# Eight-core transformer layer: row scaling ahead of residual centring on GpSimd, the fourth token block ahead of the fifth, and weights requested one at a time

## The chip, the cores and the metric

The kernel runs on the 8 cores of one Trainium2 chip, the same program on each core with its own 2048 rows of the input. The metric is device time in microseconds (us) of the slowest core. Each core has TensorE (PE, matrix multiply), VectorE (DVE), ScalarE (ACT), GpSimd (POOL) and SyncE (SP). Each engine runs its own instructions in order; engines wait for one another through counting semaphores.

## The reference

Per token row of 2048 values (2 x 8192 rows in all):

```
xn = (x - mean(x)) / sqrt(var(x) + 1e-5)
q, k, v = xn @ wq.T, xn @ wk.T, xn @ wv.T          # 16 heads of 128 each
scores = einsum('bshd,bstd->bsht', q, k)/sqrt(128)  # 16 x 16 per token, over heads
attn   = softmax(scores) applied to v, then @ wo.T
w_quant = ternary(weight), x_quant = round(xn * 127/max|xn|) clipped
ffn     = (x_quant @ w_quant.T) * scales
out     = x + attn + ffn
```

The rotation of q and k cancels inside one token's scores, so the kernel leaves it out. The attention runs within a token, between its 16 heads.

## The kernel before, in words

A core's 2048 rows are two halves of 1024. Work on TensorE is a list of 320 groups `GROUPS`; group n is one 128x512 output tile, 16 matmuls over the 2048-long contraction (`project`, L404). Ten stages follow one another, 32 groups each: `(0,SQ) (0,SK) (0,SV) (1,SQ) (1,SK) (1,SV) (0,SO) (0,SF) (1,SO) (1,SF)`; the first number is the half, SQ, SK and SV are the three projections, SO the output projection of the attention, SF the quantised product. A weight unit (128 x 2048) serves two groups and lies in one of five buffers `W`; GpSimd requests it (`w_load`, L842) as soon as the unit that used the buffer is done.

The attention of a half is spread over a later stage, one batch of 32 tokens in each of its 32 groups: half 0 over `(1,SQ)`, half 1 over `(0,SO)`. A group together with its batch is called a slot here. In slot s: TensorE forms the scores of batch s+2, turns batch s (`turn`, L456), mixes batch s-1 and projects; VectorE takes the row maxima of batch s+2 (L620), copies the turned batch s (L636) and takes the reciprocals of its sums (`row_scale`, L629); ScalarE takes four exponentials of batch s+2 (L793); GpSimd multiplies the exponentials of batch s+2 by the reciprocals (`norm`, L860), which `turn` of that batch waits for.

Stage `(0,SO)` carries a second strand. In slot s GpSimd subtracts the row means from the residual tile s (`centre_residual`, L874) into the single buffer `tb`; so it waits until VectorE has finished with tile s-1. In slot s VectorE adds the projection to residual tile s-1 (`o_out`, L673, one input from PSUM and one from SBUF) and quantises the centred tile s-1 in three instructions (`quantise_tile`: L648, two SBUF inputs; L651 and L653, one SBUF input each). Stage `(1,SO)` has `centre_residual`, `o_out` and `quantise_tile`, and no attention.

At the start the eight token blocks of half 0 (128 rows of x, 1 MB each) are requested by SyncE one after another into `KV`. For block a VectorE takes the moments (four L517, one L522), ScalarE the deviation (L736, L739), VectorE the shift (`shift`, L527), ScalarE normalises (L747), TensorE transposes in two halves of eight (L399), and VectorE and ScalarE each copy one half into `R` (`turned_tokens`, L532 and L752). TensorE transposes blocks 0 to 3, then runs group 0, block 4, group 1, block 5, group 2, block 6, group 3, block 7, group 4. Group 0 waits for the copies of blocks 0 to 3. The first five weight units are `W<-wq`, 1 MB each in HBM. In VectorE's start loop `shift(a-1)` stands behind the first moment instruction of block a, and the copy of block a-2 behind block a's moments; in ScalarE's, the copy of block a-1 stands behind the normalisation of block a.

Of the kernel before, what the change touches and what calls it, by code (L numbers as in the profile page):

```python
# [28 lines left out]
SQ, SK, SV, SF, SO = range(5)  # L29
# [73 lines left out]
def build_nc():  # L103
# [23 lines left out]
    def sem(name):  # L127
        return st.enter_context(nc.semaphore(name))
# [60 lines left out]
    d_x = [sem(f"d_x{i}") for i in range(8)]  # L189
# [323 lines left out]
    def vector_prog(e):  # L513
        def moments(a):
            e.wait_ge(d_x[a % 8], 16 * (a // 8 + 1))
            for c in range(4):
                e.bn_stats(stats[:, a % 4, c * 6:(c + 1) * 6],  # L517
                           xsub(a)[:, c * 512:(c + 1) * 512]).then_inc(v_st, 1)
                if c == 0 and 2 <= a < 8:
                    shift(a - 1)  # L520
            e.wait_ge(v_st, 5 * a + 4)
            e.bn_aggr(mv[:, a, :], stats[:, a % 4, :]).then_inc(v_st, 1)  # L522
# [154 lines left out]
        for a in range(10):  # L677
            if a < 8:
                moments(a)
            if a == 0 or a == 7:  # L680
                shift(a)
            if a >= 2:
                turned_tokens(a - 2)
            if a == 6:
                evict(1)
            if a == 8:
                evict(3)
# [45 lines left out]
    def scalar_prog(e):  # L733
        def deviation(a):
            e.wait_ge(v_st, 5 * a + 5)
            e.activation(rstd[:, a:a + 1], mv[:, a, 1:2], AF.Ln, bias=epsc[:]  # L736
                         ).then_inc(a_rs, 1)
            e.wait_ge(a_rs, 2 * a + 1)
            e.activation(rstd[:, a:a + 1], rstd[:, a:a + 1], AF.Exp, scale=-0.5  # L739
                         ).then_inc(a_rs, 1)  # L740

        def normalise(a):
            e.wait_ge(a_rs, 2 * a + 2)
            e.wait_ge(v_nm, a + 1)
            if a >= 3:
                e.wait_ge(p_xt, 2 * (a - 2))
            e.activation(xnb[a % 3], xsub(a), AF.Identity, bias=nmr[:, a:a + 1],  # L747
                         scale=rstd[:, a:a + 1]).then_inc(a_xn, 1)

        def turned_tokens(a):  # L750
            e.wait_ge(p_xt, 2 * a + 2)
            e.activation(R[0][:].rearrange("p (c n) -> p c n", n=HALF)[  # L752
                :, 8:16, a * 128:(a + 1) * 128],
                xbank[a % 2][1].rearrange("p (c n) -> p c n", n=128), AF.Copy
                ).then_inc(a_xt, 1)

        def normalise_fp32(a):
            if a < 8:
                e.wait_ge(a_xn, a + 1)
            else:  # L760
                e.wait_ge(a_rs, 2 * a + 2)
                e.wait_ge(v_nm, a + 1)
            e.activation(xsub(a), xsub(a), AF.Identity, bias=nmr[:, a:a + 1],
                         scale=rstd[:, a:a + 1]).then_inc(a_xf[a // 8], 1)

        def evict(n):
            h, stg_, ob, t = GROUPS[n]
            e.wait_ge(p_mm, n + 1)
            if stg_ == SK and ob == 0:
                if h == 0:  # L770
                    e.wait_ge(v_pk[1], 8)
                else:
                    e.wait_ge(p_av, NBATCH)
            if stg_ == SQ:
                e.activation(qk_out(h, stg_, ob, t), bank_view(n, stg_), AF.Copy,
                             scale=INV_SQRT_HD).then_inc(a_ev, 1)
            else:
                e.activation(qk_out(h, stg_, ob, t), bank_view(n, stg_), AF.Copy  # L778
                             ).then_inc(a_ev, 1)

        def exponent(h, b):
            n = h * NBATCH + b
            e.wait_ge(v_mx, n + 1)
            if n == 0:

                e.wait_ge(v_xn, 32)
                e.wait_ge(v_wa, 10)
            if n >= 3:
                e.wait_ge(p_tr, n - 2)
            if n >= 4:  # L790
                e.wait_ge(v_rs, n - 3)
            for j in range(4):
                m = e.activation(Abuf[b % 3][:, j * 128:(j + 1) * 128],  # L793
                                 sc[b % 2][:, j * 128:(j + 1) * 128], AF.Exp,
                                 bias=nmax[:, n % 4, j:j + 1],
                                 accum_out=sums[:, n % 4, j:j + 1])
            m.then_inc(a_exp, 1)

        def mixed(h, b):
            n = h * NBATCH + b  # L800
            e.wait_ge(p_av, n + 1)
            e.activation(  # L802
                QA[h][:, b * 512:(b + 1) * 512].rearrange("p (h g u) -> p g h u", h=H, u=8),
                av[:].rearrange("p (g h u) -> p g h u", h=H, u=8),
                AF.Copy).then_inc(a_av, 1)

        e.preload_act_table_set("natural_log_exp_and_others")
        e.wait_ge(g_init, 2)
        for a in range(9):
            if a < 8:  # L810
                deviation(a)
                normalise(a)
            if a >= 1:
                turned_tokens(a - 1)
            if a == 4:
                evict(0)
            if a == 6:
                evict(2)
            if a == 8:
                evict(4)  # L820
        normalise_fp32(0)
        for n, (h, stg_, ob, t) in enumerate(GROUPS):
            if n in PEAK0_AT and PEAK0_AT[n] + 1 < 8:
                normalise_fp32(PEAK0_AT[n] + 1)
            if n in MOM_AT:
                deviation(MOM_AT[n])
                normalise_fp32(MOM_AT[n])
            if stg_ == SV and ob == NOB - 1:
                exponent(h, t)
            if (h, stg_) in ATT_STAGE:  # L830
                ah, s = ATT_STAGE[h, stg_], 2 * ob + t
                if s + 2 < NBATCH:
                    exponent(ah, s + 2)
                if s >= 1:
                    mixed(ah, s - 1)
            if ON_ACT[n] and n not in (0, 2, 4):
                evict(n)
            if (h, stg_) in ATT_STAGE and ob == NOB - 1 and t == 1:
                mixed(ah, NBATCH - 1)

    def gpsimd_prog(e):
        def w_load(u):  # L842
            h, stg_ = STAGES[u // NOB]
            if u >= NW:
                e.wait_ge(p_mm, unit_done(u - NW))
            e.dma_start(out=W[u % NW][:], in_=w_in[stg_][u % NOB]  # L846
                        ).then_inc(d_w[u % NW], 16)
# [8 lines left out]
        def norm(h, b):  # L856
            n = h * NBATCH + b
            e.wait_ge(v_rs, n + 1)
            A = Abuf[b % 3].rearrange("p (j c) -> p j c", c=128)
            e.tensor_tensor(A, A, rsum[:, n % 4, :].unsqueeze(2).to_broadcast([128, 4, 128]),  # L860
                            ALU.mult).then_inc(g_norm, 1)

        def centre_residual(h, s):
            n = h * NBATCH + s
            e.wait_ge(d_xr[s % 4], 16 * (n // 4 + 1))
            if s == 0:
                e.wait_ge(d_BA, 32 + 16 * h)
            if h == 0 and s >= 1:
                e.wait_ge(v_xq, s)
            elif h == 1 and s < 2:  # L870
                e.wait_ge(g_y, NBATCH)
            elif h == 1:
                e.wait_ge(v_xq, n - 1)
            e.tensor_tensor(tb[s % 2 if h else 0], y_tile(s),  # L874
                            BA[:, (s % 2) * 512:(s % 2 + 1) * 512], ALU.add).then_inc(g_d, 1)
# [5 lines left out]

        e.memset(epsc[:], EPS).then_inc(g_init, 1)
        e.memset(ones, 1.0).then_inc(g_init, 1)
        e.wait_ge(d_x[2], 16)
        for u in range(NW):
            w_load(u)
        for n, (h, stg_, ob, t) in enumerate(GROUPS):
            if n in XN_AT:
                centre_tile(XN_AT[n])
            if stg_ == SV and ob == NOB - 1:  # L890
                norm(h, t)
            if stg_ == SO:
                centre_residual(h, 2 * ob + t)
            if (h, stg_) in ATT_STAGE:
                s = 2 * ob + t
                if s + 2 < NBATCH:
                    norm(ATT_STAGE[h, stg_], s + 2)
            if stg_ == SF:
                s = 2 * ob + t
                if s >= 1:  # L900
                    add_y(h, s - 1)
                if s == NBATCH - 1:
                    add_y(h, s)
            u = unit(h, stg_, ob)
            if n + 1 == unit_done(u) and u + NW < 160 and STAGES[(u + NW) // NOB][1] != SF:
                w_load(u + NW)
# [50 lines left out]
```

## Time and profile before

| | before |
|---|---|
| time, median of 3 runs | 1245.57 us (1242.75 to 1245.89) |
| time of the profiled execution | 1245.03 us |
| its span, slowest core (core 2) | 1243.2 us (cores 1238.1 to 1243.2) |
| mean granted TensorE clock | 0.998 to 1.000 of full speed |
| busy of the span: PE, DVE, ACT, POOL | 96%, 46%, 21%, 28% |
| PE busy in 0 to 55 us (start) | 29.35 of 55 |
| PE busy in 736 to 908 us (stage (0,SO) and its lead-in) | 160.61 of 172 |
| PE busy in 908 to 1243 us | 327.11 of 335 |

TensorE is busy nearly everywhere, so time can be gained only where it waits: at the start, in the two stages with attention, and at the seams of stages. A busy share alone does not tell what the wait hangs on; the rows below do.

### The profile page before, as it was taken

The page shows a single profiled execution, that of the slowest core. Times are in us where ns is not written, and L with a number is a line of the kernel's source. Part 1 is how long each engine was busy: PE and PEld are TensorE (multiplying, and loading weights), DVE is VectorE, ACT ScalarE, POOL GpSimd, SP SyncE. Part 2 cuts the span into 40 slices and gives each one's busy share as a digit, 9 for nine tenths or more (in the row PEclk, how much of TensorE's full clock was granted, in tenths as well). Part 3 has the DMA queues.
Part 4 walks back from the last instruction along what each step waited for, and adds up shares of the span by engine and source line. Part 5 has one row for each costly group of instructions (what it writes and reads, how often), then busy time and mean ns, then how long its engine had stood idle before and what let it go on. Part 6 is the DMA issues. An engine that isn't in the chain of part 4 may idle for free.

```text
span 1243.2 us, 18439 instructions; the slowest of 8 cores (1238.1 to 1243.2 us)
## 1 busy us (share of the span) xinstructions
PE 1190.3 (96%) x6232; PEld 575.2 (46%) x6338; DVE 567.9 (46%) x857; ACT 255.1 (21%) x748; POOL 352.8 (28%) x358
## 2 busy tenths in 40 slices
PE   2999999999999999999999999999999999999998
PEld 2444444444445555444444445555444444444443
DVE  6368312222436665643434216677632218984221
ACT  5555300000014545300000014433300000000000
POOL 1010012322323233111111114544433334543333
PEclk9999999999999999999999999999999999999999
DMA  9499555557987876899989754445354579643442
GB/s 266 95 226 242 104 108 114 124 115 171 189 167 176 161 176 132 177 224 180 203 174 199 154 101 103 103 103 119 102 158 144 159 147 241 127 136 119 146 159 76
DMA packets 64122, 190.14 MB, mean 153 GB/s; under 512 B 7584, under 2 KB 7712, under 8 KB 61984
## 3 DMA queue, kind: packets, MB, share of 16 engines
q0 software_dynamic: 18432, 67.12, 34.2%
q1 hardware_dynamic: 45600, 121.85, 31.8%
q8 instruction: 53, 0.87, 0.3%
q14 instruction: 37, 0.30, 0.1%
HBM read 230.85 MB, written 25.20 MB: 206 GB/s over the span
## 4 chain that ended last, share of the span: by engine, by line
PE 79%; issue 6%; DVE 5%; DMA 5%; POOL 3%; ACT 1%; SPq 0%; DVEq 0%; POOLq 0%; ACTq 0%
PE mm L427 76%; POOL G L860 2%; DMA KV<-x 2%; DVE G L648 2%; DMA BA<-wf 1%; DVE G L651 1%; DVE R L653 1%; DMA G<-xr 1%; POOL G L874 1%; DMA KV<-xr 1%; ACT G L793 1%; PE tr L466 0%; DMA G<-wf 0%; PE sc L450 0%; PE av L479 0%
## 5 line engine op out<-in xcount | busy, mean ns | idle before, releaser
L427 PE MATMUL mm<-R,W 128*128 128x512 bf16 x5029 | 1112.5, 380 | 13.5 <-ACT R L752 5.3
L427 PEld LDWEIGHTS mm<-R,W 128*128 128x128 bf16 x5120 | 498.0, 98 | 597.9 <-issue 13.8
L612 DVE CAST KV<-mm 128x512 bf16<-128x512 f32 x64 | 44.3, 691 | 254.7 <-PE mm L427 254.7
L665 DVE SCALAR_TENSOR_TENSOR G<-mm,wsc,S 128x512 f32<-128x512 f32 x64 | 48.1, 751 | 169.6 <-PE mm L427 169.3
L793 ACT ACTIVATE G<-sc,nmax 128x128 bf16<-128x128 f32 x256 | 90.7, 366 | 163.2 <-DVE nmax L620 152.8
L778 ACT ACTIVATE KV<-mm 128x512 bf16<-128x512 f32 x64 | 38.2, 597 | 385.2 <-PE mm L427 385.2
L874 POOL TENSOR_TENSOR G<-KV,BA 128x512 f32<-128x512 f32 x60 | 77.5, 1292 | 122.7 <-DVE R L653 109.5
L880 POOL TENSOR_TENSOR KV<-KV,G 128x512 f32<-128x512 f32 x60 | 75.9, 1266 | 120.0 <-DVE G L665 119.9
L860 POOL TENSOR_TENSOR G<-G,rsum 128x512 bf16<-128x512 bf16 x64 | 67.6, 1056 | 103.7 <-DVE rsum L629 103.7
L846 POOL DMA_DIRECT2D W<-wv x32 | 24.3, 759 | 169.7 <-PE mm L427 169.7
L846 POOL DMA_DIRECT2D W<-wk x32 | 22.0, 687 | 166.5 <-PE mm L427 166.5
L648 DVE TENSOR_TENSOR G<-G,BB 128x512 f32<-128x512 f32 x64 | 63.6, 993 | 0.0
L846 POOL DMA_DIRECT2D W<-wq x32 | 18.0, 565 | 132.5 <-PE mm L427 118.8
L793 ACT ACTIVATION_READ_ACCUMULATOR G<-sc,nmax 128x1 f32 x256 | 52.0, 203 | 0.0
L620 DVE TENSOR_REDUCE nmax<-sc 128x4 f32<-128x512 f32 x64 | 43.8, 685 | 10.4 <-PE sc L450 9.7
L629 DVE RECIPROCAL rsum<-sums 128x4 f32<-128x4 f32 x64 | 11.4, 178 | 80.9 <-ACT G L793 47.5
L563 DVE TENSOR_TENSOR R<-G,BB 128x512 bf16<-128x512 f32 x32 | 24.6, 776 | 49.4 <-POOL G L853 49.4
L517 DVE BATCH_NORM_STATS2 stats<-KV 128x6 f32<-128x512 f32 x64 | 40.0, 681 | 12.8 <-DMA KV<-x 12.8
L673 DVE TENSOR_TENSOR KV<-mm,KV 128x512 f32<-128x512 f32 x60 | 41.3, 689 | 6.8 <-POOL G L874 3.4
L636 DVE COPY G<-tr 128x1024 bf16<-128x1024 bf16 x64 | 43.6, 680 | 0.4 <-PE tr L469 0.4
L853 POOL TENSOR_TENSOR G<-G,BA 128x512 f32<-128x512 f32 x32 | 41.1, 1288 | 3.4 <-DMA G<-xr 2.9
L802 ACT ACTIVATE R<-av 128x512 bf16<-128x512 f32 x64 | 38.9, 608 | 13.7 <-PE av L479 13.7
(62 smaller groups left out, 570.7 us busy)
## 6 DMA issues: line engine op xcount, KB each, us to landing
G<-wf SPq DMA_DIRECT2D x37, 512.0 KB, 7.2
KV<-x SPq DMA_DIRECT2D x16, 1024.0 KB, 11.5
W<-wq POOLq DMA_DIRECT2D x32, 512.0 KB, 9.7
W<-wk POOLq DMA_DIRECT2D x32, 512.0 KB, 7.8
W<-wv POOLq DMA_DIRECT2D x32, 512.0 KB, 7.8
W<-wo POOLq DMA_DIRECT2D x32, 512.0 KB, 6.3
W<-wfq SPq DMA_DIRECT2D x32, 512.0 KB, 3.6
KV<-xr SPq DMA_DIRECT2D x60, 256.0 KB, 4.9
```

Of the source, the lines that this page charges most:

```text
L427: m = e.matmul(mm[n % 4][:], W[u % NW][:, c * 128:(c + 1) * 128], mov, start=(c == 0), stop=(c == KC - 1))
L612: e.tensor_copy(qk_out(h, stg_, ob, t), bank_view(n, stg_)).then_inc(v_ev, 1)
L620: e.tensor_reduce(nmax[:, n % 4, :], sc[b % 2][:].rearrange("p (j c) -> p j c", c=128), axis=AX.X, op=ALU.max, negate=True).then_inc(v_mx, 1)
L636: e.tensor_copy(ATV[b % 2], tr[:]).then_inc(v_tr, 1)
L648: e.tensor_tensor(buf, buf, BB[:, t * 512:(t + 1) * 512], ALU.mult).then_inc(v_dq, 1)
L665: e.scalar_tensor_tensor(tb[s % 2], mm[n % 4][:], wsc[:, 0:1], S[:, (s % 2) * 512:(s % 2 + 1) * 512], ALU.mult, ALU.mult).then_inc(v_ev, 1)
L673: e.tensor_tensor(y_tile(s), mm[n % 4][:], y_tile(s), ALU.add).then_inc(v_ev, 1)
L793: m = e.activation(Abuf[b % 3][:, j * 128:(j + 1) * 128], sc[b % 2][:, j * 128:(j + 1) * 128], AF.Exp, bias=nmax[:, n % 4, j:j + 1], accum ...
L846: e.dma_start(out=W[u % NW][:], in_=w_in[stg_][u % NOB]).then_inc(d_w[u % NW], 16)
L860: e.tensor_tensor(A, A, rsum[:, n % 4, :].unsqueeze(2).to_broadcast([128, 4, 128]), ALU.mult).then_inc(g_norm, 1)
L874: e.tensor_tensor(tb[s % 2 if h else 0], y_tile(s), BA[:, (s % 2) * 512:(s % 2 + 1) * 512], ALU.add).then_inc(g_d, 1)
L880: e.tensor_tensor(y_tile(s), y_tile(s), tb[s % 2], ALU.add).then_inc(g_y, 1)
```

## The change

Three edits. On GpSimd, in a slot that has both, `norm` of batch s+2 is issued ahead of `centre_residual` of tile s; only stage `(0,SO)` has both. At the start VectorE and ScalarE copy block 3 before they touch block 4, and the shift of block 3 moves from inside block 4's moments to ahead of them. The five first weight units, which all waited for token block 2, are requested singly, behind blocks 1, 3, 4, 5 and 6.

```diff
@@ vector_prog, moments(a)
-                if c == 0 and 2 <= a < 8:
+                if c == 0 and 2 <= a < 8 and a != 4:
                     shift(a - 1)
@@ vector_prog, start loop
-            if a == 0 or a == 7:
+            if a == 3:
+                turned_tokens(1)
+            if a in (0, 3, 7):
                 shift(a)
-            if a >= 2:
+            if a == 3:
+
+                turned_tokens(2)
+                turned_tokens(3)
+            elif a == 2 or a >= 6:
                 turned_tokens(a - 2)
@@ scalar_prog, start loop
+            if a == 4:
+                turned_tokens(3)
             if a < 8:
                 deviation(a)
                 normalise(a)
-            if a >= 1:
+            if a >= 1 and a != 4:
                 turned_tokens(a - 1)
@@ gpsimd_prog
-        e.wait_ge(d_x[2], 16)
         for u in range(NW):
+            e.wait_ge(d_x[(1, 3, 4, 5, 6)[u]], 16)
             w_load(u)
...
-            if stg_ == SO:
-                centre_residual(h, 2 * ob + t)
             if (h, stg_) in ATT_STAGE:
                 s = 2 * ob + t
                 if s + 2 < NBATCH:
                     norm(ATT_STAGE[h, stg_], s + 2)
+            if stg_ == SO:
+                centre_residual(h, 2 * ob + t)
```

GpSimd in the first slots of stage (0,SO), before (L860 is `norm`, L874 `centre_residual`, L846 a weight request):

```order
L846 DMA W<-wo 128x2048
L874 TENSOR_TENSOR G<-KV,BA 128x512
L860 TENSOR_TENSOR G<-G,rsum 128x512
L874 TENSOR_TENSOR G<-KV,BA 128x512
L860 TENSOR_TENSOR G<-G,rsum 128x512
```

And with the change (L868 is `norm`, L882 `centre_residual`, L854 a weight request):

```order
L854 DMA W<-wo 128x2048
L868 TENSOR_TENSOR G<-G,rsum 128x512
L882 TENSOR_TENSOR G<-KV,BA 128x512
L868 TENSOR_TENSOR G<-G,rsum 128x512
L882 TENSOR_TENSOR G<-KV,BA 128x512
```

Within a slot the two GpSimd operations have changed places; the weight request now follows the centring directly.

VectorE at the start, from the moments of block 3 on, before (L517 and L522 are moments, L527 a shift, L532 a copy of a transposed block):

```order
L522 BN_AGGR mv<-stats 128x2
L532 COPY R<-sc 128x8x128
L517 BN_STATS stats<-KV 128x6
L527 TENSOR_SCALAR nmr<-mv,cols 128x1
L517 BN_STATS stats<-KV 128x6 x3
L522 BN_AGGR mv<-stats 128x2
L532 COPY R<-tr 128x8x128
L517 BN_STATS stats<-KV 128x6
L527 TENSOR_SCALAR nmr<-mv,cols 128x1
L517 BN_STATS stats<-KV 128x6 x3
L522 BN_AGGR mv<-stats 128x2
L532 COPY R<-sc 128x8x128
```

And with the change:

```order
L522 BN_AGGR mv<-stats 128x2
L532 COPY R<-sc 128x8x128
L527 TENSOR_SCALAR nmr<-mv,cols 128x1
L532 COPY R<-tr 128x8x128
L532 COPY R<-sc 128x8x128
L517 BN_STATS stats<-KV 128x6 x4
L522 BN_AGGR mv<-stats 128x2
```

The copies of blocks 2 and 3 and the shift of block 3 now stand ahead of the moments of block 4; before, they stood behind the first arrival of block 4 (the shift), behind its moments (block 2) and behind those of block 5 (block 3).

## Rows read from the trace of the kernel before

**Rows 1.** The page, busy time: engine, us, share of the span, instructions.
```profile
PE 1190.3 (96%) x6232; PEld 575.2 (46%) x6338; DVE 567.9 (46%) x857; ACT 255.1 (21%) x748; POOL 352.8 (28%) x358
```
**Rows 2.** Waits of PE, 740 to 910 us: total, times, longest us.
```profile
PE tr L466 <- POOL G L860: 8.4, 25, 0.7
```
**Rows 3.** Waits of DVE, 740 to 910 us.
```profile
DVE rsum L629 <- POOL G L860: 33.4, 26, 1.3
DVE nmax L620 <- PE sc L450: 3.3, 2, 2.2
```
**Rows 4.** Timeline of a slot, 850 to 856 us: start, duration us, engine, operation.
```profile
850.64 0.68 DVE L620 TENSOR_REDUCE nmax<-sc 128x4 f32<-128x512 f32 x1
850.88 1.26 POOL L874 TENSOR_TENSOR G<-KV,BA 128x512 f32<-128x512 f32 x1 [2.22 <-DVE R L653]
852.12 1.03 POOL L860 TENSOR_TENSOR G<-G,rsum 128x512 bf16<-128x512 bf16 x1
852.82 0.21 ACT L793 ACTIVATION_READ_ACCUMULATOR G<-sc,nmax 128x1 f32 x1
853.21 0.18 DVE L629 RECIPROCAL rsum<-sums 128x4 f32<-128x4 f32 x1 [1.28 <-POOL G L860]
853.99 0.68 DVE L648 TENSOR_TENSOR G<-G,BB 128x512 f32<-128x512 f32 x1
855.65 0.68 DVE L620 TENSOR_REDUCE nmax<-sc 128x4 f32<-128x512 f32 x1
```
**Rows 5.** Timeline of DVE and POOL in slot 30, near 897 us.
```profile
897.18 1.04 POOL L860 TENSOR_TENSOR G<-G,rsum 128x512 bf16<-128x512 bf16 x1
897.33 0.69 DVE L673 TENSOR_TENSOR KV<-mm,KV 128x512 f32<-128x512 f32 x1 [0.92 <-POOL G L874]
897.93 0.83 DVE L648 TENSOR_TENSOR G<-G,BB 128x512 f32<-128x512 f32 x1
```
**Rows 6.** Timeline of DVE and POOL in stage (1,SO), near 1069 us.
```profile
1069.05 1.26 POOL L874 TENSOR_TENSOR G<-KV,BA 128x512 f32<-128x512 f32 x1 [1.26 <-DVE R L653]
1069.41 1.45 DVE L648 TENSOR_TENSOR G<-G,BB 128x512 f32<-128x512 f32 x1
```
**Rows 7.** Timeline near 745 us: the first norms of half 1.
```profile
745.09 0.17 DVE L629 RECIPROCAL rsum<-sums 128x4 f32<-128x4 f32 x1
745.40 1.04 POOL L860 TENSOR_TENSOR G<-G,rsum 128x512 bf16<-128x512 bf16 x1 [4.17 <-DVE rsum L629]
```
**Rows 8.** Timeline where stage (0,SF) begins.
```profile
904.18 3.40 PE L427 MATMUL mm<-R,W 128*128 128x512 bf16 x15 [1.19 <-DVE R L653]
```
**Rows 9.** Timeline of the start, 0 to 60 us.
```profile
11.31 2.47 DVE L517 BATCH_NORM_STATS2 stats<-KV 128x6 f32<-128x512 f32 x4 [0.81 <-DMA KV<-x]
14.40 0.69 DVE L517 BATCH_NORM_STATS2 stats<-KV 128x6 f32<-128x512 f32 x1 [0.25 <-DMA KV<-x]
14.93 2.81 POOL L846 DMA_DIRECT2D W<-wq  x5 [13.63 <-DMA KV<-x]
25.75 1.87 PE L399 MATMUL sc<-ident_s,G 128*128 128x128 bf16 x16 [2.15 <-ACT G L747]
28.41 0.69 DVE L517 BATCH_NORM_STATS2 stats<-KV 128x6 f32<-128x512 f32 x1 [2.17 <-DMA KV<-x]
31.36 1.00 ACT L752 ACTIVATE R<-sc 128x1024 bf16<-128x1024 bf16 x1
32.89 6.18 PE L427 MATMUL mm<-R,W 128*128 128x512 bf16 x15 [5.27 <-ACT R L752]
34.71 0.69 DVE L517 BATCH_NORM_STATS2 stats<-KV 128x6 f32<-128x512 f32 x1 [2.80 <-DMA KV<-x]
44.14 0.68 DVE L517 BATCH_NORM_STATS2 stats<-KV 128x6 f32<-128x512 f32 x1
```
**Rows 10.** The request of token block 7: its start us, and us to its landing.
```profile
L267 SPq DMA_DIRECT2D KV<-x x1: 667/667/667, 5.2 to 5.2; - x1
DMA to landing us min/median/max: 36.9/36.9/36.9
```

## The prediction

> **What bounds the kernel now.** I read the busy line first: TensorE works in 1190.3 us of the 1243.2 us span [rows 1], so every microsecond that can move is one of its waits. Then its waits by releaser in stage (0,SO), the one stage that the GpSimd swap touches: 8.4 us in 25 waits for `norm`, L860 [rows 2]. Read alone, that promises 8.4 us. The third view is the same stretch for VectorE, which asks whether TensorE's wait is the cause or the sign of a slower loop. VectorE waits for TensorE's scores twice only, 3.3 us in all, and otherwise for its reciprocals' input, 33.4 us in 26 waits [rows 3].
>
> The timeline of one slot says what that last wait is. VectorE takes row maxima at 850.64; ScalarE's fourth sum is read out at 852.82, done at 853.03; the reciprocals start at 853.21; `o_out` and L648 follow (853.99), the tile is finished, and the next row maxima start at 855.65 [rows 4]. That is 5.01 us a slot. The reciprocals are put down to `norm`, which ended 852.12 + 1.03 = 853.15, a moment later than ScalarE. But in the code they need only the norm of four batches earlier; what they need newly is the exponentials. So the stage runs at a loop through VectorE and ScalarE, row maxima, exponentials, reciprocals, `o_out`, quantising, in which neither TensorE nor `norm` has a part. TensorE's wait per slot (8.4 / 25 = 0.34 us) is its surplus: its own work needs about 5.01 - 0.34 = 4.67 us of a slot. And the stage ends with VectorE: TensorE starts (0,SF) at 904.18 after 1.19 us of waiting for L653, the last instruction of quantising [rows 8].
>
> Last, the timeline of the start: group 0 begins at 32.89 after a wait of 5.27 us for ScalarE's copy of block 3, which ran at 31.36, behind block 4's normalisation [rows 9].
>
> **Part 1, `norm` ahead of `centre_residual`.** Removed: a wait that is no bound, so 0 us from it. TensorE can run further ahead, and waits for VectorE's copy or at the seam to (0,SF) instead. Moved: `norm` no longer follows the centring (850.88 + 1.26 = 852.14, then 852.12 to 853.15) into the time when VectorE reads PSUM or idles; it starts as soon as its reciprocals are there. The step from reciprocals to norm, where GpSimd is free, is 745.40 - (745.09 + 0.17) = 0.14 us [rows 7]. So in the slot of rows 4 it would start at 853.21 + 0.18 + 0.14 = 853.53 and end at 853.53 + 1.03 = 854.56. That lies over `o_out` and over the start of L648 at 853.99.
>
> What does it cost VectorE to run beside a GpSimd tensor operation? In (1,SO) the centring runs 1069.05 to 1070.31, and L648, which has two SBUF inputs, takes 1.45 us from 1069.41 instead of 0.68: it ends at 1070.86, which is 0.55 behind GpSimd's end [rows 6]. The same for `norm`, bf16, in slot 30: norm ends 898.22, L648 takes 0.83 and ends 898.76, 0.54 behind; `o_out`, one input from PSUM, has its usual 0.69 under the same norm [rows 5]. So L648 is held until GpSimd is done, and then needs about 0.55. GpSimd's own operations keep their 1.03 and 1.26.
>
> The Trainium skill states this too ("GPSIMD Engine Reference", Key points: GpSimd shares SBUF interfaces with VectorE and contends with VectorE instructions that have two SBUF inputs or run in a 2-port mode; "Trainium Architecture — The Big Picture", What this means for kernel authors, calls the shared port pair "an exclusive lock"). It speaks against this edit. Rows 6 agree; a strict reading, the whole L648 behind the lock, would make each slot 0.57 us longer and the part 16.4 us.
>
> The price per slot: L648 would end at 854.56 + 0.55 = 855.11 instead of 853.99 + 0.68 = 854.67, so 0.44 us. All behind it (L651, L653, the next row maxima) moves by that. L651 and L653 start after norm has ended and are not held; the centring starts behind L653 as before and still covers only row maxima and copy. There are 29 slots with both a norm (0 to 29) and a quantised tile (1 to 31): 29 x 0.44 = 12.8 us. Slot 30 gets back the 0.83 - 0.68 = 0.15 us that rows 5 show. Sum +12.6 us. Cover: the 1.28 us that VectorE waits for exponentials lies ahead of the hold and doesn't absorb it, since the exponentials start only from its own row maxima. Bounds: from below 0 us, if norm came late enough that L648 is already running (it has 853.99 - 853.53 = 0.46 us in hand for that not to happen), or 29 x 0.15 = 4.4 us by slot 30's hold; from above 29 x (1.45 - 0.68) = 22.3 us by rows 6. I take 0.44, since it uses this norm's length and the end-to-end distance that two unlike overlaps share (0.54 and 0.55). GpSimd's weight request comes about 1.03 us earlier behind the centring; no one waits for it. What is behind the held L648 on VectorE is the next batch's maxima, and for these wait ScalarE, `norm` and TensorE. Nothing later gives the time back: (0,SF) starts when quantising ends and is TensorE's own work.
>
> **Part 2, the start.** With the copies of block 3 ahead of block 4's work, group 0 waits for TensorE's transposes of block 3, done at 25.75 + 1.87 = 27.62; ScalarE's copy then takes 1.00, and from copy start to first matmul before were 32.89 - 31.36 = 1.53 us. So group 0 could begin near 27.7 + 1.53 = 29.2, 3.7 us earlier [rows 9]. Against that, the first weight unit is now requested behind block 1 (11.31) and not block 2 (14.40), 3.1 us earlier, into the transfer of block 3. Blocks alone come 14.40 - 11.31 = 3.1 us apart, beside weights 34.71 - 28.41 = 6.3 us [rows 9], so half of the 3.1 us goes to the weights: blocks from 3 on come up to 1.55 us later. How much slack block 3 has no row shows, so I halve the 1.55: its chain slips by perhaps 0.8, and group 0 comes near 30.0, 2.9 us earlier.
>
> Does the rest follow? Block 4's moments now stand behind the copies, yet its transposes come only behind group 0's 6.18 us; that holds. Block 7 is the next limit: its request at 5.2 landed 36.9 us later, 42.1, and its first moment instruction ran at 44.14, behind VectorE's eviction of group 1 [rows 9, 10]. Behind that instruction stands the shift of block 6, then its transposes. If everything moved 2.9 us earlier, that instruction would be due at 41.2, before its data. With block 7 at 42.1 + 0 to 1.55, I take 42.9, it runs 44.14 - 42.9 = 1.2 us earlier, and the transposes of block 6, block 7 and group 4 with it. Sum -1.2 us. Bounds: -3.7 us if block 7 comes early (single requests leave more of the engines to x), +0.5 us if it comes after 44.14 and a weight unit with it. Requesting the units singly costs nothing else: three GpSimd waits in an idle engine; the units are needed one per 3.6 us or more from group 0 on.
>
> **Sum.** The profiled execution took 1245.03 us: 1245.0 + 12.6 - 1.2 = 1256.4 us. It stands 0.5 us under the median shown, within the spread of 3.1 us of the three runs, so I add nothing.
>
> **Rivals.** (A) TensorE's wait is the cause, and norm's earlier end removes it: 1245.0 - 8.4 - 1.2 = 1235.4 us, faster. Rows 2 speak for it; rows 3, rows 4 and the seam in rows 8 against it. (B) No hold at this place: GpSimd yields or starts late, so L648 keeps 0.68; the stage stays at 5.01 us a slot, and only the start counts: 1243.8 us, not slower. It decides at norm's start: later than L648's by 0.1 us is enough. Against it is the 0.46 us margin, and rows 5, where this very pair collided. (C) The start gains nothing or loses, since block 7 lands beyond 44.14: 1245.0 + 12.6 + 0.5 = 1258.1 us. For it: the weights take half. (D) Block 7 does not limit, and the start gains 3 us: 1254.6 us. (E) The change does not reach the loop, because TensorE is the bound in part of the stage: if ten slots had slack for the hold, 1256.4 - 4.4 = 1252.0 us. Against it: VectorE waited for scores only twice in the whole stretch [rows 3].
>
> **Chances.** Forecast 0.58; C 0.14, D 0.12, E 0.07, B 0.05, A 0.04. The forecast's own spread is 0.40 to 0.48 us a slot, so 1255 to 1258; with C, D, E and the 0.57 us of a strict hold (12.6 + 3.8 = 16.4) the range is 1251.5 to 1260.0. What a measurement can tell from no change is about 0.3%, 3.7 us. Faster is A, 0.04; within 0.3% is B with a little of E, 0.06; slower is the rest, 0.90.
>
> **What would show it.** In the profile after: the mean of L648 in stage (0,SO) near 1.12 us instead of 0.68; row maxima 5.45 us apart instead of 5.01; `norm` starting 0.14 us behind the reciprocals and ending before L651; TensorE's waits in the stage longer in total, by about 12 us, and no longer put down to `norm`; `o_out` still 0.69; group 0 near 30.0, the first moments of block 7 waiting for their DMA near 42.9. Wrong would be: L648 at 0.68 (then B), slots at or under 4.8 us (then A), L651 or L653 longer than they are now (then the hold reaches further than I say), or L517 of block 7 with no wait for data (then D).

## The result and the profile after

| | before | changed |
|---|---|---|
| median of the runs | 1245.09 us | 1260.58 us |
| ratio of the executions, 95% interval | | 1.0124 (1.0104 to 1.0144) |
| the same, timed once more beside other kernels | 1245.68 us | 1259.54 us, 1.0116 (1.0099 to 1.0132) |
| span of the profiled execution, slowest core | 1243.2 us (core 2) | 1258.3 us (core 0) |
| spans of the eight cores | 1238.1 to 1243.2, mean 1241.1 | 1251.9 to 1258.3, mean 1254.5 |

The kernel is 1.2% slower. One of its four executions took 1462.7 us with one die at a lower clock; the ratios and their intervals leave such executions out, and without it the median is 1260.2 us. I forecast slower, at 1256.4 us in a range to 1260.0; the measured 1260.6 us lies 4.2 us above the forecast and just outside the range. The mechanism in stage (0,SO) came as forecast. The gain that I forecast for the start did not come, and a third, small term was missing.

The busy line of the changed kernel's page (its slowest core, core 0), to hold against [rows 1]:

```profile
PE 1199.3 (95%) x6338; PEld 576.6 (46%) x6338; DVE 585.4 (47%) x857; ACT 255.4 (20%) x748; POOL 348.6 (28%) x358
```

Its waits of TensorE and of VectorE in 740 to 925 us, stage (0,SO), against [rows 2, 3] (what waits, for what: us in all, times, longest us; L868 is `norm`, L882 `centre_residual`):

```profile
PE av L479 <- ACT R L808: 19.2, 26, 1.0
PE mm L427 <- DVE R L653: 2.5, 1, 2.5
...
DVE rsum L629 <- ACT G L799: 38.1, 30, 1.3
DVE KV L673 <- POOL G L882: 3.3, 3, 1.5
DVE nmax L620 <- PE sc L450: 3.3, 2, 2.2
```

The 8.4 us that TensorE waited for `norm` [rows 2] are gone, every one of them. In their place stand 19.2 us of waiting for ScalarE's copy of the mixed batch, which follows the same exponentials. VectorE's wait before the reciprocals, put down to `norm` before [rows 3], is now put down to ScalarE and has kept its 1.3 us: `norm` had only ended a moment later. VectorE's busy time rose by 585.4 - 567.9 = 17.5 us, without one instruction more. L648 in this stage has 13.0 us of it (21.9 us before, 34.9 after, 32 instructions each), and that is the loss of the stage. Most of the rest is L648 in (1,SO), +2.9 us between these two cores, beside the centring.

The timeline of one slot of the changed kernel, core 0, against [rows 4]:

```profile
856.10 0.18 DVE L629 RECIPROCAL rsum<-sums 128x4 f32<-128x4 f32 x1 [1.28 <-ACT G L799]
856.27 0.69 DVE L673 TENSOR_TENSOR KV<-mm,KV 128x512 f32<-128x512 f32 x1
856.43 1.03 POOL L868 TENSOR_TENSOR G<-G,rsum 128x512 bf16<-128x512 bf16 x1 [0.87 <-DVE rsum L629]
856.88 1.14 DVE L648 TENSOR_TENSOR G<-G,BB 128x512 f32<-128x512 f32 x1
858.12 0.43 DVE L651 TENSOR_SCALAR G<-G 128x512 f32<-128x512 f32 x1
858.65 0.43 DVE L653 TENSOR_SCALAR R<-G 128x512 bf16<-128x512 f32 x1
858.99 0.68 DVE L620 TENSOR_REDUCE nmax<-sc 128x4 f32<-128x512 f32 x1
859.22 1.27 POOL L882 TENSOR_TENSOR G<-KV,BA 128x512 f32<-128x512 f32 x1 [1.76 <-DVE R L653]
...
864.45 0.68 DVE L620 TENSOR_REDUCE nmax<-sc 128x4 f32<-128x512 f32 x1
```

`Norm` starts 0.15 us behind the reciprocals and ends at 857.46. L648 takes 1.14 us and ends at 858.02, 0.56 behind `norm`. `O_out` (L673), under the same `norm`, keeps 0.69. Row maxima are 864.45 - 858.99 = 5.46 us apart instead of 5.01. Of the 31 intervals between the 32 row maxima of this half, the first three are as before, all 28 others are longer by 0.45 us, and so it is on each of the eight cores.

The start of the changed kernel, core 0, against [rows 9]: the moments that wait for data, the weight requests (L854) and TensorE's first groups.

```profile
12.03 0.69 POOL L854 DMA_DIRECT2D W<-wq  x1 [10.73 <-DMA KV<-x]
...
29.72 5.53 PE L427 MATMUL mm<-R,W 128*128 128x512 bf16 x16 [1.26 <-ACT R L758]
...
36.81 0.69 DVE L517 BATCH_NORM_STATS2 stats<-KV 128x6 f32<-128x512 f32 x1 [2.44 <-DMA KV<-x]
...
40.23 1.05 PE L399 MATMUL sc<-ident_s,G 128*128 128x128 bf16 x16 [0.63 <-ACT G L753]
...
44.32 0.69 DVE L517 BATCH_NORM_STATS2 stats<-KV 128x6 f32<-128x512 f32 x1 [3.42 <-DMA KV<-x]
47.74 1.01 PE L399 MATMUL tr<-ident_s,G 128*128 128x128 bf16 x8 [3.00 <-ACT G L753]
49.39 4.27 PE L427 MATMUL mm<-R,W 128*128 128x512 bf16 x16
```

Group 0 begins at 29.72, 3.2 us earlier than in [rows 9]. Then the blocks are missing: block 6 comes at 36.81 (before 34.71), block 7 at 44.32. The shift of block 5 stands behind block 6's first moment instruction and the shift of block 6 behind block 7's, so TensorE waits 0.63 us before it can transpose block 5, in front of group 2, and 3.00 us before it can transpose block 6, in front of group 3. Behind the long wait its clock is lower, as the stretches of core 0 show (columns: stretch, its length, busy us of PE, PEld, DVE, ACT, POOL, granted clock, DMA share, GB/s):

```profile
40.00:47.20 7.20, 4.51 (x32) 2.39 (x32) 3.68 (x8) 3.08 (x4) 0.00 (x0) 1.00 0.66 121
47.20:50.80 3.60, 3.06 (x20) 2.27 (x21) 1.46 (x4) 2.97 (x6) 0.00 (x0) 0.53 0.00 0
50.80:60.00 9.20, 9.20 (x56) 4.62 (x54) 1.32 (x3) 4.90 (x5) 0.00 (x0) 1.00 0.01 2
```

0.53 is nearly all at 1.2 GHz instead of 2.4, and group 3 takes 4.27 us instead of 3.62.

**Where the 15.1 us between the slowest cores went** (1258.3 - 1243.2), from the same instruction to the same instruction, core 0 after against core 2 before: start, to VectorE's copy of block 7, 54.38 - 53.10 = +1.3; from there to the first row maxima of half 1, -2.0 (a stretch that takes 682.2 to 684.2 us on the cores of the changed kernel and 683.0 to 686.0 before); row maxima of half 1, 166.1 - 153.4 = +12.7; from the last of them to (0,SF)'s first output, 17.6 - 17.2 = +0.4; (0,SF) and the first residual tiles of (1,SO), +1.4; the rest of (1,SO), +1.5, where the clock stood at 0.50 behind a wait of 3.3 us; the end -0.1. By the mean of eight cores: start +0.5, stage +12.7, seam to (0,SF) +1.0, all else -0.8.

### The profile page after: what moved, and what is told of

Same layout as the page of the kernel before. It is cut to its first block, busy times and chain, and to the rows that moved or that the text cites. A ratio compares the mean times of both kernels' runs of the same rounds, so it can differ in the third digit from the quotient of the medians.

```text
span 1258.3 us, 18549 instructions; the slowest of 8 cores (1251.9 to 1258.3 us)
## 1 busy us (share of the span) xinstructions
PE 1199.3 (95%) x6338; PEld 576.6 (46%) x6338; DVE 585.4 (47%) x857; ACT 255.4 (20%) x748; POOL 348.6 (28%) x358
## 4 chain that ended last, share of the span: by engine, by line
PE 80%; DVE 7%; DMA 4%; ACT 4%; issue 4%; DVEq 0%; SPq 0%; POOL 0%; ACTq 0%; POOLq 0%
PE mm L427 77%; ACT G L799 4%; DMA KV<-x 3%; DVE G L648 3%; DVE nmax L620 2%; DVE G L651 1%; DMA G<-xr 1%; PE tr L466 1%; PE sc L450 1%; PE sc L446 1%; PE tr L469 1%; PE av L479 1%; DMA G<-wf 0%; POOL G L882 0%; SPq L267 0%
## 5 line engine op out<-in xcount | busy, mean ns | idle before, releaser
L868 POOL TENSOR_TENSOR G<-G,rsum 128x512 bf16<-128x512 bf16 x64 | 67.6, 1056 | 140.0 <-DVE rsum L629 140.0
L882 POOL TENSOR_TENSOR G<-KV,BA 128x512 f32<-128x512 f32 x60 | 76.9, 1282 | 100.1 <-DVE R L653 85.6
L648 DVE TENSOR_TENSOR G<-G,BB 128x512 f32<-128x512 f32 x64 | 79.5, 1242 | 0.0
L854 POOL DMA_DIRECT2D W<-wv x32 | 24.4, 762 | 172.2 <-PE mm L427 172.2
L854 POOL DMA_DIRECT2D W<-wk x32 | 17.6, 551 | 170.4 <-PE mm L427 170.4
L854 POOL DMA_DIRECT2D W<-wq x32 | 18.0, 564 | 134.0 <-PE mm L427 99.9
L517 DVE BATCH_NORM_STATS2 stats<-KV 128x6 f32<-128x512 f32 x64 | 39.9, 679 | 14.7 <-DMA KV<-x 14.7
L479 PE MATMUL av<-G 128*128 128x128 bf16 x256 | 24.6, 218 | 20.8 <-ACT R L808 20.6
L673 DVE TENSOR_TENSOR KV<-mm,KV 128x512 f32<-128x512 f32 x60 | 41.3, 689 | 5.7 <-POOL G L882 3.3
```

The source lines that it names most:

```text
L648: e.tensor_tensor(buf, buf, BB[:, t * 512:(t + 1) * 512], ALU.mult).then_inc(v_dq, 1)
L673: e.tensor_tensor(y_tile(s), mm[n % 4][:], y_tile(s), ALU.add).then_inc(v_ev, 1)
L854: e.dma_start(out=W[u % NW][:], in_=w_in[stg_][u % NOB]).then_inc(d_w[u % NW], 16)
L882: e.tensor_tensor(tb[s % 2 if h else 0], y_tile(s), BA[:, (s % 2) * 512:(s % 2 + 1) * 512], ALU.add).then_inc(g_d, 1)
```

## The experiments

Each is compared with the kernel before, run on the same chip. "Copy of block 7" is the start of VectorE's last L532, the mark by which I compare starts; its mean over the cores of one profiled execution was 51.99 us before (50.92 to 53.10) and 52.53 after (51.51 to 54.38).

**1. The two halves of the change apart, then the two halves of the start.** `swap_only` has the GpSimd edit alone:

```diff
-            if stg_ == SO:
-                centre_residual(h, 2 * ob + t)
             if (h, stg_) in ATT_STAGE: ... norm(ATT_STAGE[h, stg_], s + 2)
+            if stg_ == SO:
+                centre_residual(h, 2 * ob + t)
```

> The kernel before with one edit: norm ahead of centre_residual on GpSimd; the start is as before. Theory H (hold): norm runs 0.15 us behind the reciprocals and holds L648, 1.13 us instead of 0.68, in 28 slots of the VectorE-ScalarE loop and, by 0.3 us, at the seam: row maxima 5.46 us apart, stage 12.9 us longer on every core, copy of block 7 on VectorE at 52.0 us on the mean of the cores as before; time 1245 + 12.9 = 1258, up to 1259.5 where TensorE's longer wait at the seam to (0,SF) (2.4 us) costs the slowest core clock. Rival S (the start has a share of the loss): then this kernel is 1 to 3 us faster than the changed one's 1260.6. Rival N (the hold depends on the start's shift): slots of 5.01.

Measured: ratio 1.0092 (1.0073 to 1.0112), 1258.43 us against 1246.32. Row maxima of half 1 last 165.96 to 166.26 us on the eight cores (153.2 to 153.4 before). L648 of this kernel in 740 to 925 us (durations in ns, min/median/max):

```profile
L648 DVE TENSOR_TENSOR G<-G,BB x32: 681/1131/1141, 754.2 to 919.5; 128x512 f32<-128x512 f32 x32
```

Theory H holds, and N is out. The interval contains the forecast 1 + 12.9 / 1245 = 1.0104. Rival S is not out by this run: the kernel is 2.2 us faster than the changed one's 1260.6, as S says, but the two were timed in different sets, and the intervals of their ratios overlap. The next runs look at the start itself.

`start_only` has the three start edits without the GpSimd edit.

> The kernel before with the start edits alone (copies of block 3 early, weights singly); GpSimd's stage order as before. Theory W (the early first weight unit takes transfer time from the token blocks): block 7's moments wait for data until about 44.3, copy of block 7 at 52.5 on the mean of the cores, 0.5 us later than before, on single cores up to 54.4 where TensorE falls to the lower clock while it waits for block 6; slots 5.01; time 1244.5 to 1247.5. Rival (the prediction on record): copy of block 7 1.2 us earlier than before, time 1243.9.

Measured: ratio 1.0004 (0.9990 to 1.0018). Block 6's moments wait for data until 36.2 to 37.4 us, block 7's until 42.9 to 43.6; copy of block 7 at 51.86 on the mean. So the start is worth nothing that these runs can tell: the ratio's interval reaches from -1.2 to +2.2 us, with the recorded -1.2 us at its edge. The late blocks of theory W came, its +0.5 us did not. The same start code stands in the changed kernel and its repeat, with the copy of block 7 at 52.53 and 52.04 us; so one execution tells this mark to about half a microsecond. No core fell to the lower clock at the start this time.

`copies_only` leaves the weight requests as before:

```diff
-            e.wait_ge(d_x[(1, 3, 4, 5, 6)[u]], 16)     # inside the loop
+        e.wait_ge(d_x[2], 16)                          # ahead of it, as before
```

> The kernel before with the copies of block 3 ahead of block 4's work, all five weight requests behind block 2 as before. Theory W: blocks land as before, block 7 at 42.1, so its moments run about 42.2 instead of 44.14 and the copy of block 7 comes at 50.5 to 51 on the mean of the cores (52.0 before); time 1243.5 to 1244.5. Group 0 starts at 29.0 to 29.5. Rival C (the early copies themselves push block 4's moments too far back): copy of block 7 at 52 or later, time 1245 or more.

Measured: ratio 0.9968 (0.9955 to 0.9981), 1243.28 us. Copy of block 7 at 49.64 on the mean (48.60 to 50.91), 2.3 us earlier than before. The time fell by 1245 x 0.0032 = 4.0 us (2.4 to 5.6); the start by itself gives no more than the lower end of that, and where the rest comes from I did not follow. The copy comes earlier than expected (50.5 to 51 us). The landing at 42.1 us from which I worked is that of core 2 [rows 10]: on the mean of the eight cores it landed at 40.9 before and at 40.0 here.

`weights_only` has the early single requests and the old order of the copies.

> The kernel before with the weight requests singly behind blocks 1, 3, 4, 5, 6, the order of VectorE and ScalarE as before. Theory W: blocks 6 and 7 land 2 to 3 us later than before (moments of block 6 at 36.5 to 38, of block 7 at 44 or later); since VectorE reached block 7 only at 44.1 anyway, the copy of block 7 moves by 0 to +1 us; group 0 0.5 to 1 us later than before; time 1245 to 1246.5. Rival (weights singly leave the blocks their bandwidth): block 6 at 34.7 or earlier, time 1244 to 1245.

Measured: ratio 1.0019 (1.0006 to 1.0032), 1248.78 us. Copy of block 7 at 54.78 on the mean, 2.8 us later than before: W in direction, nearly three times its size. The timeline of core 2 shows which data comes late:

```profile
12.72 0.69 POOL L846 DMA_DIRECT2D W<-wq  x1 [11.42 <-DMA KV<-x]
...
24.96 0.69 DVE L517 BATCH_NORM_STATS2 stats<-KV 128x6 f32<-128x512 f32 x1 [1.66 <-DMA KV<-x]
...
31.44 0.69 DVE L517 BATCH_NORM_STATS2 stats<-KV 128x6 f32<-128x512 f32 x1 [2.58 <-DMA KV<-x]
...
35.55 5.87 PE L427 MATMUL mm<-R,W 128*128 128x512 bf16 x16 [5.31 <-ACT R L752]
37.97 0.69 DVE L517 BATCH_NORM_STATS2 stats<-KV 128x6 f32<-128x512 f32 x1 [3.03 <-DMA KV<-x]
```

The moments of blocks 4, 5 and 6 start at 24.96, 31.44 and 37.97 instead of 22.10, 28.41 and 34.71: 2.9 to 3.3 us late each, from block 4 on. The first request stands at 12.72; before it stood at 14.93 [rows 9]. This core's blocks were late by up to 1.4 us already ahead of that, so the mean of the eight cores says more: the first request stands 3.3 us earlier (12.2 instead of 15.5), and blocks 4 to 7 land 2.9, 2.6, 2.9 and 2.5 us later. So the two halves of the start edit cancel nearly: -2.3 us from the copies, +2.8 from the requests, measured one by one; together -0.1.

Is it the early first request, or that they are single? `copies_w2` keeps the copies early and the requests single, with the first one back behind block 2:

```diff
-            e.wait_ge(d_x[(1, 3, 4, 5, 6)[u]], 16)
+            e.wait_ge(d_x[(2, 3, 4, 5, 6)[u]], 16)
```

> Early copies of block 3, and the weight units requested singly, but behind blocks 2, 3, 4, 5, 6, so the first one no earlier than in the kernel before. Theory E (the loss comes from the early first request: weights share the engines half and half from 3.1 us earlier on, and the blocks make that up at half rate): block 6's moments near 34 us, copy of block 7 near 49.7 on the mean of the cores, time 1242 to 1244 as with the copies alone. Rival R (the single requests as such slow the blocks): block 6 at 36 or later, time 1245 or more.

Measured: ratio 0.9982 (0.9972 to 0.9991), 1243.50 us; block 6's moments at 34.0 to 35.1, copy of block 7 at 50.20 on the mean. Theory E: three quarters of the harm of the requests went with one index. The remaining 0.6 us against `copies_only` lies within what one execution tells.

**2. The change once more, for the sum.**

> The changed kernel again, beside the others. If the parts add (norm ahead alone gave a ratio of 1.0092, the start edits alone 1.0004): ratio 1.0090 to 1.0110, row maxima 5.46 us apart, copy of block 7 at 52 to 52.5 us on the mean of the cores, one to three cores with one stretch at the lower TensorE clock at the seam to (0,SF). Rival (the parts make each other worse): ratio 1.012 or more.

Measured: 1.0116 (1.0099 to 1.0132), a little above the range for "the parts add" and below the rival's 1.012, which the first measurement, 1.0124, reaches; the sum of the parts, 1.0096, lies 0.2% below, and the intervals of the parts are as wide as that. Copy of block 7 at 52.04 on the mean. I call it additive as far as these runs can tell; whether 1 to 2 us come from the two halves together stays open.

**3. What holds what.** `norm_behind` makes `norm` wait until L648 is done, so that it meets L651 and L653 instead, which have one SBUF input:

```diff
             e.wait_ge(v_rs, n + 1)
+            if h == 1 and 3 <= b:
+                e.wait_ge(v_dq, 2 * (b - 3) + 1)
```

> Norm ahead of centre_residual as in the change, but it also waits until L648 of its slot is done; the start is as before. Its place is then beside L651 and L653, which have one SBUF input each. Theory P (instructions that read one fp32 SBUF input into SBUF are held too): L653, which starts about 0.5 us behind norm's start, ends about 0.3 us behind norm's end and takes 0.8 us instead of 0.43; slots 5.4 us, time about 1256. Theory Q (only two SBUF inputs are held): L648, L651, L653 at 0.68, 0.43, 0.43, slots 5.01, time 1245 to 1247, TensorE's wait for norm gone and in its place a wait for VectorE, no gain.

Measured: ratio 1.0156 (1.0136 to 1.0177), slots of 5.65 us, the slowest kernel of all. Its timeline, core 2:

```profile
853.52 0.68 DVE L648 TENSOR_TENSOR G<-G,BB 128x512 f32<-128x512 f32 x1
854.31 0.43 DVE L651 TENSOR_SCALAR G<-G 128x512 f32<-128x512 f32 x1
854.35 1.28 POOL L862 TENSOR_TENSOR G<-G,rsum 128x512 bf16<-128x512 bf16 x1 [2.67 <-DVE G L648]
854.84 1.07 DVE L653 TENSOR_SCALAR R<-G 128x512 bf16<-128x512 f32 x1
855.83 0.68 DVE L620 TENSOR_REDUCE nmax<-sc 128x4 f32<-128x512 f32 x1
```

Theory P in kind, but dearer than its 0.8 us, 5.4 us and 1256 us. L653 ends at 855.91, 0.28 behind `norm`. And `norm` itself takes 1.28 instead of 1.03: L651 had started 0.04 us before it. So the hold works both ways, and whoever comes second waits. Rival B of the prediction had put a late `norm` at 1243.8 us; here `norm` is late, and the kernel takes 1264.9.

`one_input` makes L648 an instruction with one SBUF input, by a constant in place of the per-token factor of the quantising, which is left out:

```diff
-            e.tensor_tensor(buf, buf, BB[:, t * 512:(t + 1) * 512], ALU.mult
-                            ).then_inc(v_dq, 1)
+            e.tensor_scalar(buf, buf, 24.0, None, ALU.mult).then_inc(v_dq, 1)
```

> Norm ahead of centre_residual as in the change, and L648 multiplies by a constant, so it has one SBUF input; the per-token factor of the quantising is left out. The start is as before. Theory P: this L648 is held too, it ends 0.3 us behind norm's end and takes 0.85 us instead of the 0.43 of L651; slots 5.2 us, time about 1250. Theory Q: it takes 0.43, slots 4.76 us, where TensorE begins to bound, time 1237 to 1239.

Measured: 1249.36 us, 1.0032 (1.0017 to 1.0048), slots of 5.20 us. Core 2:

```profile
852.15 1.03 POOL L859 TENSOR_TENSOR G<-G,rsum 128x512 bf16<-128x512 bf16 x1 [0.87 <-DVE rsum L629]
852.59 0.87 DVE L648 TENSOR_SCALAR G<-G 128x512 f32<-128x512 f32 x1
853.57 0.43 DVE L650 TENSOR_SCALAR G<-G 128x512 f32<-128x512 f32 x1
```

It ends at 853.46, again 0.28 behind `norm` (853.18). P, close to its numbers (0.85 us, 5.2 us, 1250 us). The Trainium skill names both kinds that contend ("GPSIMD Engine Reference", Key points: VectorE instructions with two SBUF inputs, and those in a 2-port mode); the trace agrees for both, if L651 is of the second kind, for which speaks that it takes 0.43 us where L648 takes 0.68.

`norm_halves` splits `norm` in two instructions of 256 columns, ahead of the centring as in the change:

```diff
+                for j in (0, 2):
+                    m = e.tensor_tensor(A[:, j:j + 2, :], A[:, j:j + 2, :],
+                        rsum[:, n % 4, j:j + 2].unsqueeze(2).to_broadcast([128, 2, 128]), ALU.mult)
```

> Norm ahead of centre_residual as in the change, and norm as two instructions of 256 columns each in stage (0,SO); start as before. Theory I (the hold lasts one GpSimd instruction, then the engine that waits gets in): a half takes about 0.6 us, L648 ends 0.55 us behind the first half's end instead of behind the whole norm's, so about at its unheld time, and the second half is stretched; L651 may then be held by it: slots 5.0 to 5.3 us, time 1245 to 1254. Theory L (GpSimd keeps the path over both halves): slots 5.5 to 5.7 us, time 1259 or more.

Measured: 1.0060 (1.0038 to 1.0081), slots of 5.25 us. First the durations of the two halves of one `norm` on core 2 (ns, min/median/max):

```profile
L862 POOL TENSOR_TENSOR G<-G,rsum x2: 604/827/1050, 850.0 to 850.5; 128x256 bf16<-128x256 bf16 x2
```

And the timeline of the same moment:

```profile
849.96 1.63 POOL L862 TENSOR_TENSOR G<-G,rsum 128x256 bf16<-128x256 bf16 x2 [0.87 <-DVE rsum L629]
850.40 0.71 DVE L648 TENSOR_TENSOR G<-G,BB 128x512 f32<-128x512 f32 x1
851.22 0.65 DVE L651 TENSOR_SCALAR G<-G 128x512 f32<-128x512 f32 x1
```

Theory I. L648 ends 0.55 behind the first half (850.56), the second half is stretched from 0.60 to 1.05, and ends 0.28 before L651 does. The two engines take turns, one instruction each.

**4. Is the stage bound by the loop through VectorE?** `oout_ahead` moves `o_out` of tile s-1 into VectorE's wait for the exponentials; all else, GpSimd too, is as before:

```diff
                 turned(ah, s)
+                if stg_ == SO and s >= 1:
+                    o_out(h, s - 1)
                 if s + 2 < NBATCH:
                     row_scale(ah, s + 2)
```

> The kernel before with one edit on VectorE: in stage (0,SO) o_out of tile s-1 stands ahead of row_scale of batch s+2, so in the 1.28 us in which VectorE waits for the exponentials. GpSimd as before, centring first, so norm runs while VectorE reads PSUM. If the loop through VectorE and ScalarE bounds the stage: it shrinks by 0.61 us to 4.40, TensorE's own 4.7 us take over, slots 4.7 us, stage 8 to 9.5 us shorter, time 1236 to 1238. If TensorE's wait for norm is the bound (rival A of the prediction), the slots stay near 5.0 and the time at 1245.

Measured: 0.9909 (0.9888 to 0.9930), 1232.6 to 1235.4 us, slots of 4.56 us, row maxima of half 1 in 140.5 instead of 153.4 us. Timeline, core 2:

```profile
852.44 0.69 DVE L620 TENSOR_REDUCE nmax<-sc 128x4 f32<-128x512 f32 x1
852.46 1.27 POOL L877 TENSOR_TENSOR G<-KV,BA 128x512 f32<-128x512 f32 x1 [2.29 <-DVE R L653]
...
853.68 1.04 POOL L863 TENSOR_TENSOR G<-G,rsum 128x512 bf16<-128x512 bf16 x1
853.83 0.69 DVE L673 TENSOR_TENSOR KV<-mm,KV 128x512 f32<-128x512 f32 x1
...
855.01 0.18 DVE L629 RECIPROCAL rsum<-sums 128x4 f32<-128x4 f32 x1 [0.50 <-ACT G L796]
855.12 0.69 DVE L648 TENSOR_TENSOR G<-G,BB 128x512 f32<-128x512 f32 x1
```

The wait before the reciprocals shrinks from 1.28 to 0.50, L648 meets an idle GpSimd, and `norm`, still behind the centring, runs under `o_out`, which it doesn't hold. TensorE's waits in the stage are now 1.3 us in all. Rival A of the prediction is out: `norm` is where it was, and the stage is 12.9 us shorter. My own number for TensorE's work was too large; it needs 4.56 us a slot, not 4.67, so the gain beat my 8 to 9.5.

`oout_swap` adds the GpSimd edit of the change to it.

> O_out ahead of row_scale, and norm ahead of centre_residual. L648 then starts right behind the reciprocals, before norm can. Rival B of the prediction (where L648 runs first, it keeps 0.68 and GpSimd waits) in its strict form says slots of 4.56 as with o_out alone, time 1234. Theory P (GpSimd waits for L648, then runs beside L651 and L653 and holds one of them): L648 0.68, norm 1.2 us or longer, L651 or L653 about 1.0 us, slots 5.0 to 5.3 us, time 1246 to 1254.

Measured: 1243.2 us in a single execution, so without an interval; slots of 4.98 us, just below P's 5.0 to 5.3. Core 2:

```profile
853.47 0.69 DVE L648 TENSOR_TENSOR G<-G,BB 128x512 f32<-128x512 f32 x1
853.70 1.35 POOL L863 TENSOR_TENSOR G<-G,rsum 128x512 bf16<-128x512 bf16 x1 [0.87 <-DVE rsum L629]
854.27 1.07 DVE L651 TENSOR_SCALAR G<-G 128x512 f32<-128x512 f32 x1
```

P: L648 comes first and keeps 0.69, `norm` waits for it, and then L651 waits for `norm` (1.07, ending 0.29 behind it). The strict form of rival B, slots of 4.56 us, is out. The GpSimd edit costs 0.42 us a slot here too.

**5. The parts that gain, together.** `oout_copies` is the kernel before with `o_out` ahead and the early copies.

> The kernel before with the two edits that each gained alone: o_out ahead of row_scale on VectorE (ratio 0.9909) and the early copies of block 3 (0.9968); weight requests and GpSimd order as before. If the parts add, ratio 0.986 to 0.989, time 1230 to 1232: slots 4.56, copy of block 7 at 49.6 us on the mean of the cores. Rival (the stage before it, or the transfers at the seams, swallow the start's gain): 1233 or more.

Measured: 1229.94 us against 1245.58, ratio 0.9874 (0.9856 to 0.9891): 1.3% faster than before, 30 us faster than the changed kernel. Copy of block 7 at 49.6 on the mean, slots of 4.56; both gains arrive whole.

## Why the prediction was right or wrong

- **TensorE's wait for norm is no bound: right.** It went to zero and the stage grew ([rows 2], waits above); `oout_ahead` shows the loop that does bound.
- **Norm holds L648, 0.44 us a slot: right,** 0.45 measured; the end of L648 0.56 behind `norm` where I took 0.55. `O_out`, L651 and L653 were not held, as said.
- **Sum of part 1, +12.6 us: 12.7 to the last row maxima and 0.3 more at the seam**, where slot 29's hold is only partly given back. I had counted 29 slots less 0.15; measured it is 28 slots of 0.45 plus 0.3. A miss of 0.3 to 0.4 us.
- **Sum of part 2, -1.2 us: wrong; this is the step that failed.** Measured alone it is 0.04% (-1.2 to +2.2 us by the interval), in the profiles -0.1 to +0.5 us on the mean of the cores. The failing sentence is "half of the 3.1 us goes to the weights: blocks from 3 on come up to 1.55 us later". The runs show 2.5 to 2.9 us on blocks 4 to 7 for a first request 3.3 us earlier (`weights_only`). My reading of it: the blocks lose about half of that lead in transfer, and they make it up while the weights still take half, which needs about the whole lead. With 2.5 us, block 7's own delay in `weights_only`, in place of my 0.8 the same sum puts block 7 at 42.1 + 2.5 = 44.6 and the term at +0.5, what the changed kernel's profile shows. The Trainium skill states the sharing ("DMA: Bandwidth & Descriptors", SWDGE vs HWDGE vs iDMA: the two kinds of requests feed different queues of one engine, which it serves in turn). Rows 9 agree, blocks 6.3 us apart beside weights and 3.1 alone, and they hold for the time of making up as well, which I left out.
- **Group 0 near 30.0: right,** 28.8 to 30.7 on the eight cores. **Block 7 is the next limit: right,** its moments wait for data on all eight cores, at 42.9 to 44.4 us; but block 6 was a second one, at 36.8 on core 0, and put 0.6 us of wait in front of group 2, which I had not looked for.
- **The clock: missing.** Behind the longer wait for L653 at the seam to (0,SF), 2.3 to 2.5 us instead of 1.0 to 1.2 [rows 8], three of the changed kernel's cores fell to the lower level. Core 1, after and then before, around that seam:

```profile
905.00:914.50 9.50, 7.20 (x46) 3.64 (x44) 6.79 (x13) 1.28 (x3) 2.63 (x3) 1.00 0.27 84
914.50:919.00 4.50, 4.49 (x13) 1.71 (x14) 2.14 (x4) 0.00 (x0) 1.17 (x1) 0.62 0.04 16
```

```profile
903.00:908.00 5.00, 3.78 (x18) 1.62 (x18) 2.86 (x7) 0.60 (x1) 1.26 (x1) 1.00 0.34 108
```

  From the last row maxima to the first output of (0,SF) such a core takes 19.1 to 19.3 us, the others 17.5 to 17.6: some 1.6 us. It was so on 3, 2, 2, 4 and 1 of the eight cores in the profiles of the changed kernel, its repeat, `swap_only`, `norm_behind` and `norm_halves`, and on none in those of the kernel before, `start_only`, `copies_only`, `weights_only` and `oout_ahead`. The length of the wait alone does not decide: in the changed kernel core 1 fell behind 2.31 us and core 2 did not behind 2.54. Nor was the slowest core of any of these five profiles struck at this seam. In the changed kernel it is core 0, which fell at the start and in (1,SO); single cores of the kernel before (cores 1 and 5 near 517 us) and of `start_only` (cores 4 and 5 in (1,SO)) fall at such other places too. So the clock at the seam adds 0.7 us to the mean of the cores in the changed kernel's profile, and what it adds to the slowest core is not shown.
- **The rivals.** A and B fell, B also in its premise: a `norm` that comes later meets the next instruction (`oout_swap`, `norm_behind`). C ("1258.1 us") was the nearest; it had a start without gain, but not its mechanism, and I gave it 0.14. D and E fell.
- **The range.** Its upper end was drawn below its own sums: the strict hold gives 1245.0 + 16.4 - 1.2 = 1260.2 us, and with C's start 1261.9, yet I wrote 1260.0. It had no term for the clock either. The changed kernel's repeat, 1259.5, lies in the range and the first measurement doesn't; that this falls on one side or the other of 1260.0 is chance, the forecast's centre is 3 to 4 us low either way. Of that 1.1 to 1.7 come from the start and 0.4 from the stage. The rest I would put to the clock, at the seam and, on the slowest core, at other places; this is argued from the profiles and not isolated by a run.

## What to carry to other kernels

A wait of the busiest engine names the last to come, not the bound: follow the loop, and ask which engine's order repeats at just the slot's length. Before an operation of GpSimd is moved, look at what VectorE reads at the new place; here it cost nothing beside `o_out`, which reads PSUM, and beside the three instructions of quantising it cost nearly its whole overlap on one side or the other. Where two streams of transfers share the engines, count the delay as nearly the full time that the rival starts earlier (2.5 to 2.9 us for 3.3 here), not as half of it.

## What the runs showed of the hardware

- GpSimd and VectorE exclude each other one instruction at a time, and the second waits, whichever it is: L648 1.14 for 0.68 behind `norm`; `norm` 1.28 for 1.03 behind L651 and 1.37 behind L648. That GpSimd is held too I had not expected.
- The distance from GpSimd's end to the held instruction's end is 0.55 us with two SBUF inputs (0.54 to 0.56 in five kernels) and 0.28 with one fp32 input (0.28 to 0.29 in four). Both are 0.13 to 0.15 below the instruction's free duration, so a held instruction seems to have part of its fixed cost behind it, which no run isolates.
- Under GpSimd's operation an instruction with one PSUM and one SBUF input keeps its 0.69 us.
